# A four-layer graph network on eight Trainium2 cores: ELU of a first-layer head in its own buffer and later in the next head, and one more mask compare a head on VectorE

## The chip, the cores and the metric

One Trainium2 chip, all 8 cores (two dies, cores 0 to 3 and 4 to 7). Each core computes one of eight graphs; no data passes between cores. The metric is device time in microseconds of the slowest core.

## The reference

Per core x is 2048 x 128 and adj 2048 x 2048 with ones at a density of 1/256. Four layers, each x = x + layer(relu(layernorm(x)), adj).

```python
# layer 0: graph attention, H = 8 heads of D = 32, then an output attention of width 128
h   = einsum('bnf,hfd->bhnd', x, W1)
e   = leaky_relu(f1[..., :, None] + f2[..., None, :], 0.2)     # f1, f2: h times the halves of a1
att = softmax(where(adj > 0, e, -9e15))
hp  = elu(einsum('bhij,bhjd->bhid', att, h))                   # heads side by side: xc, 2048 x 256
h2  = xc @ W2; one more masked attention over h2; elu(...) + x
# layer 1: maximum over the neighbours' rows, two products, layer norm, relu
# layer 2: graph attention of 4 heads of 32, slope 0.2, no elu
# layer 3: mean over in-neighbours, two products, leaky_relu 0.1
```

## The kernel before

The 2048 nodes are T = 16 tiles of 128. A (L128) holds the adjacency as bytes, AT (L129) its transpose times 56, so that one byte is an fp8 one. The change lies in the attention heads of layer 0 (`LA`, 8 heads, "first layer") and of layer 2 (`LC`, 4 heads, "middle layer"), which share all code.

The exponential of a leaky relu of a sum is one of two products, according to the sign of the sum. A head therefore sums twice: over neighbours where the sum is positive and over those where it is not. For each tile jb of 128 source nodes, one of 16 steps of a head:

- **Sign.** ScalarE compares the row factors in Rb (broadcast to 128 partitions) with a column factor q and writes a byte mask into a slot of the ring `ours` (L626, 128x2048). In the tiles of `DIRECT` (L108) VectorE makes this mask instead (L934), one step ahead: after masking jb it compares jb + 1.
- **Mask.** VectorE ands the bytes with AT as 128x512 integers (L929). In tiles that are not in `WHOLE` (L109) it also writes the complement, "other" (L928).
- **Products.** TensorE adds into PSUM, 16 times with two matmuls (L1331 to L1343). In a whole tile the first matmul takes the mask and 132 columns (L1335) and the second the plain adjacency and 66 (L1337): the complement is had by subtraction, with a negated copy of V. In a split tile both take 66 columns, on mask and complement (L1340, L1342).

The ring has RING = 8 slots: sign n waits until TensorE is done with tile n - 8 (L625), as does a compare of VectorE (L933). Each engine runs its own written order; the numbers `END_AT`, `EXP_AT`, `ELU_AT`, `SPLIT_AT`, `ROUND_AT`, `LIST_AT` (L79 to L83) say behind which step jb the other work of a head stands:

- VectorE, jb 2: finish_head of the head before (L841): waits for its last matmul, empties PSUM in two halves into Zs (L851, L852, which let TensorE begin the next head half by half, L1331), joins the two sums, divides, and in the first layer writes the minimum with 0 into xc (L865); in the middle layer it adds to X (L863).
- ScalarE, jb 6 (first layer): elu_exp (L604), the exponential of that minimum in place (L607). VectorE, jb 4: elu (L867), max(o, 0) + E into xc (L872), o still in Zs.
- VectorE, jb 5: split of the next head's factors, part 0, into Zs (L830, L831). ScalarE, jb 9: rounded (L609), which rounds Zs to half precision (L614) and waits for part 0. VectorE, jb 11 and 12: parts 1 and 2 (L835, L839).
- VectorE, jb 7 (first layer): list_tile (L899), the indices of a tile's neighbours for layer 1, by repeated maxima of eight from keys that GpSimd writes (L493).

Vbuf's two halves (V) alternate between heads; Rb's two rows likewise, loaded by the SP queue one head ahead. Before the heads GpSimd adds Hn to X (L496, semaphore `with_rows`); Hn is not read by the heads and is written again by the next layer norm. After the last first-layer head VectorE makes one more list, finishes, and TensorE starts the output attention from xc.

```python
                        if jb not in DIRECT[L]:
                            wait(act, s["pe"], n + 1 - RING)
                            act.activation(ours[n % RING].bitcast(I8), Rb[:, u, :], ACT.Sign,
                                           bias=q[:, jb, h:h + 1], scale=-1.0).then_inc(s["sg"], 1)
```

Of the kernel before, what the change touches and what calls it, by code (L numbers as in the profile page):

```python
# [6 lines left out]
ALU = mybir.AluOpType  # L7
ACT = mybir.ActivationFunctionType
# [6 lines left out]
P = 128  # L15
# [42 lines left out]
def wait(eng, s, value):  # L58

    if value > 0:  # L60
        eng.wait_ge(s, value)


def build(nc, x, adj, W1, a1, W2, a2, Wself, bself, Wneigh, bneigh, gamma, beta, WC, aC, W3, B3, out):
    _, N, F = x.shape
    T = N // P
    LA = Layer("gat_heads", W1.shape[0], W1.shape[2], 1)
    LB = Layer("gat_out", 1, F, W1.shape[0] * W1.shape[2] // P)
    LC = Layer("gat_mid", 4, WC.shape[1] // 4, 1)
# [6 lines left out]
    PAIRS, QUADS = T // 2, T // 4  # L76
    assert len(ROOM) == T and max(ROOM) == LIST

    END_AT, EXP_AT, ELU_AT = 2, 6, 4  # L79
    MEAN_AT, MEAN_EXP_AT, MEAN_ELU_AT = 1, 3, 4  # L80
    SPLIT_AT = (5, 11, 12)
    ROUND_AT = (9,)
# [22 lines left out]
    GOTS = 6  # L105
    GATHERED = [sum(ROOM[t % GOTS:t + 1:GOTS]) for t in range(T)]

    DIRECT = {LA: (6, 13), LC: (3, 8, 13)}  # L108
    WHOLE = {LA: [t for t in range(T) if t % 5 != 2], LC: [t for t in range(T) if t % 4 != 1]}  # L109

    HALVES = 2 * T
    FIRST, BESIDE, LATER = range(0, 2), range(2, 2 + PAIRS), range(2 + PAIRS, HALVES)
# [8 lines left out]
    with ExitStack() as ctx:  # L121
        def sb(name, shape, dt=F32):
            return ctx.enter_context(nc.sbuf_tensor(name, shape, dt))

        def sem(name):
            return ctx.enter_context(nc.semaphore(name))
# [4 lines left out]
        Hn = sb("Hn", [P, T, F])  # L131
# [6 lines left out]
        Zs = sb("Zs", [P, T * 2 * LA.C])[:, :]  # L138
# [32 lines left out]
        d = sb("d", [P, T, 8])  # L171
# [3 lines left out]
        rden = sb("rden", [P, T])  # L175
# [18 lines left out]
        xc = xcbuf[:, :].rearrange("p (t c) -> p t c", t=T)  # L194
# [6 lines left out]
        rows8 = Rb[:, 1, 0:KEYS * F].rearrange("p (k f) -> p k f", k=KEYS)  # L201
        more = Rb[:, 1, KEYS * F:(KEYS + 1) * F]

        mean = hsum[:, 0:LA.H * LA.C].rearrange("p (h c) -> p h c", c=LA.C)[:, :, 0:LA.D]
        meanT = big[:, 2, 0:HIDDEN].rearrange("p (k i) -> p k i", i=P)
        mean_row = big[:, 2, HIDDEN:HIDDEN + F + 2]
# [56 lines left out]
        def WH(L):  # L263
# [28 lines left out]
        S = {L: {k: sem(f"{L.name}_{k}") for k in (  # L292
            "T",
            "hT",
            "W",
            "ev",
            "v",
            "cb",
            "exp",
            "row",  # L300
# [23 lines left out]
        with_rows = sem("with_rows")  # L324
# [229 lines left out]
        def _(act):  # L554
# [48 lines left out]

            def elu_exp(h):  # L604
                act.wait_ge(S[LA]["pv"], h * POST[LA] + MINNED)
                E = xc[:, :, h * LA.D:(h + 1) * LA.D]
                act.activation(E, E, ACT.Exp).then_inc(S[LA]["e"], 1)  # L607

            def rounded(L, h, k):  # L609

# [6 lines left out]
            def heads(L):  # L617
                s = S[L]
                for h in range(L.H):
                    u = h % 2  # L620
                    rows_arrived(act, L, h)
                    for jb in range(T):
                        n = h * T + jb
                        if jb not in DIRECT[L]:
                            wait(act, s["pe"], n + 1 - RING)  # L625
# [62 lines left out]
            for g, tiles in enumerate(BANK_TILES):  # L688
                for t in range(tiles.start, tiles.stop):
                    at = (t - tiles.start) * LB.C  # L690
# [46 lines left out]
        def _(dve):  # L737
# [103 lines left out]
            def finish_head(L, h, v):  # L841
                s, C, D = S[L], L.C, L.D
                z = Zs.rearrange("p (t g c) -> p t g c", t=T, g=2)
                zn = Zs.rearrange("p (n c) -> p n c", c=C)
                g0, zt = z[:, :, 0, :], z[:, :, 1, :]
                o = zt[:, :, 0:D]
                Rh = Rc[:, h * T:(h + 1) * T]
                acc = ps[:, :, :].rearrange("p b (n x) -> p (b n) x", n=4)
                dve.wait_ge(s["pe"], (h + 1) * T)
                for half in (slice(0, T), slice(T, 2 * T)):  # L850
                    v(dve.tensor_copy(zn[:, half, :], acc[:, half, C:2 * C]))  # L851
                    v(dve.scalar_tensor_tensor(zn[:, half, :], zn[:, half, :], 1.0 / LOW, acc[:, half, 0:C], ALU.mult, ALU.add))  # L852
                if L is LA and h == LA.H - 1:
                    mv(dve.tensor_copy(mean_flat.rearrange("p (h d) -> p h d", d=D), mean))
                v(dve.scalar_tensor_tensor(zt, zt, math.exp(-GQ), Rh.rearrange("p (t o) -> p t o", o=1).broadcast_to([P, T, C]), ALU.mult, ALU.mult))
                v(dve.tensor_tensor(zt, zt, g0, ALU.add))

                v(dve.tensor_tensor(rden[:, :], zt[:, :, D], lone[:, :], ALU.add))
                v(dve.reciprocal(rden[:, :], rden[:, :]))
                v(dve.tensor_tensor(o, o, rden[:, :].rearrange("p (t o) -> p t o", o=1).broadcast_to([P, T, D]), ALU.mult))  # L860
                if L is LC:
                    at = slice(h * D, (h + 1) * D)
                    v(dve.tensor_tensor(X[:, :, at], X[:, :, at], o, ALU.add))  # L863
                else:
                    v(dve.tensor_scalar(xc[:, :, h * D:(h + 1) * D], o, 0.0, None, ALU.min))  # L865

            def elu(L, h, v):  # L867

                E = xc[:, :, h * L.D:(h + 1) * L.D]
                o = Zs.rearrange("p (t g c) -> p t g c", t=T, g=2)[:, :, 1, 0:L.D]  # L870
                dve.wait_ge(S[L]["e"], h + 1)
                v(dve.scalar_tensor_tensor(E, o, 0.0, E, ALU.max, ALU.add))  # L872

            mv = Chain(dve, mean_v)

# [36 lines left out]
            def heads(L):  # L912
# [3 lines left out]
                for h in range(L.H):  # L916
                    for jb in range(T):
                        n = h * T + jb
                        A32 = AT[:, jb, :].bitcast(I32)
                        mine, other = ours[n % RING], theirs[n % RING]  # L920
                        if jb in DIRECT[L]:
                            dve.wait_ge(s["ds"], h * len(DIRECT[L]) + DIRECT[L].index(jb) + 1)
                        else:
                            signs += 1
                            dve.wait_ge(s["sg"], signs)

                        if jb not in WHOLE[L]:
                            dve.scalar_tensor_tensor(other, mine, ALL_BITS, A32, ALU.bitwise_xor, ALU.bitwise_and)  # L928
                        dve.tensor_tensor(mine, mine, A32, ALU.bitwise_and).then_inc(s["p"], 1)  # L929
                        if jb + 1 in DIRECT[L]:  # L930

# [12 lines left out]
                        if jb == END_AT and h > 0:  # L944
                            finish_head(L, h - 1, v)
                        if jb == ELU_AT and h > 0 and L is LA:
                            elu(L, h - 1, v)
# [6 lines left out]
                if L is LA:  # L954
                    list_tile(LISTS_2[0])
                finish_head(L, L.H - 1, v)
                if L is LA:
                    elu(L, L.H - 1, v)
# [5 lines left out]
            f = Chain(dve, w_fold)  # L964
# [41 lines left out]
            v = Chain(dve, S[LA]["v"])  # L1006
# [57 lines left out]
            c = Chain(dve, gchain)  # L1064
# [20 lines left out]
            v = Chain(dve, S[LB]["v"])  # L1085
# [32 lines left out]
            v = Chain(dve, s["pv"])  # L1118
# [19 lines left out]
            g = M["sage"]  # L1138
# [61 lines left out]
            v = Chain(dve, S[LC]["v"])  # L1200
# [15 lines left out]
            v = Chain(dve, pool_v)  # L1216
# [22 lines left out]
        def _(pe):  # L1239
# [76 lines left out]
            def heads(L):  # L1316
# [3 lines left out]
                for h in range(L.H):  # L1320
                    pe.wait_ge(s["sa"], (h + 1) * ROUNDED)
                    pe.wait_ge(s["sv"], (h + 1) * SPLITS)
                    for jb in range(T):
# [4 lines left out]
                        for i in range(T):  # L1328
# [4 lines left out]
                            two = ps[:, i // 2, i % 2 * 256:(i % 2 + 1) * 256].rearrange("p (g x) -> p g x", g=2)[:, :, 0:Gc]  # L1333
                            if jb in WHOLE[L]:
                                pe.matmul(two, mine[:, at], v[:, Gc:3 * Gc],  # L1335
# [180 lines left out]
```

## Time and profile before

| | us |
|---|---|
| median of 3 runs | 961.71 (959.15 to 962.44) |
| the profiled execution's own time | 960.76 |
| its span, slowest core (core 1) | 958.8 |
| busy in the span: TensorE / VectorE / ScalarE / GpSimd | 500.4 / 602.0 / 432.3 / 265.1 |
| first-layer heads, core 1, first sign to last elu | 95.3 to 349.2 |
| middle-layer heads, first sign to last PSUM copy | 781.0 to 896.5 |

Times in the trace are microseconds from the span's start. PE is TensorE, DVE VectorE, ACT ScalarE, POOL GpSimd. "PEclk" is the granted clock of TensorE as a share of 2.4 GHz. L numbers are lines of the kernel before. An instruction's length includes its filling and draining, so consecutive ones of an engine can overlap in the list by some 0.08 us.

### The profile page before, as it was taken

To read this page: it belongs to the slowest core of one execution; us is meant where nothing else is said; L and a number is where in the kernel's file an instruction comes from. 1 tells how busy PE (TensorE), PEld (TensorE's weight loads), DVE (VectorE), ACT (ScalarE), POOL (GpSimd) and SP (SyncE) were. 2 spreads that over 40 slices of the span, in tenths; PEclk is the share of its full clock that TensorE was granted. 3 is DMA by queue.
4 is the path that set the end of the run, shared out by engine and by line. 5 is a ranking of instruction groups with operands and counts; after the bars stand their busy time and mean duration, and the time that the engine had idled before them with its cause. 6 is when DMAs were issued, how large, how long until landed. Compare 5 with 4: busy or idle time off the path is not lost.

```text
span 958.8 us, 17704 instructions; the slowest of 8 cores (933.0 to 958.8 us)
## 1 busy us (share of the span) xinstructions
PE 500.4 (52%) x7721; PEld 474.2 (49%) x7721; DVE 602.0 (63%) x1243; ACT 432.3 (45%) x381; POOL 265.1 (28%) x236
## 2 busy tenths in 40 slices
PE   1466687777878767867430000000012258978398
PEld 0355687776877766867330000000012258978387
DVE  2668788898889977999540221111103858998655
ACT  1676999998899821000320000000000359889222
POOL 3101101111011122456027777778830000000000
PEclk9976799999999988998775555555555568988799
DMA  8594011101110000000021212111120021000001
GB/s 253 161 335 142 1 46 46 46 2 46 46 46 2 3 1 1 1 3 8 0 69 55 55 52 55 55 52 47 44 67 0 0 90 46 26 23 2 1 8 38
DMA packets 20578, 47.32 MB, mean 49 GB/s; under 512 B 7041, under 2 KB 13122, under 8 KB 16914
## 3 DMA queue, kind: packets, MB, share of 16 engines
q1 hardware_dynamic: 14706, 35.14, 11.4%
q0 software_dynamic: 5792, 11.03, 4.3%
q8 instruction: 61, 1.00, 0.4%
q14 instruction: 19, 0.16, 0.1%
HBM read 42.70 MB, written 3.45 MB: 48 GB/s over the span
## 4 chain that ended last, share of the span: by engine, by line
DVE 31%; PE 24%; POOL 17%; ACT 12%; issue 9%; DMA 4%; another core or an unknown queue 2%; SPq 0%; DVEq 0%; ACTq 0%
POOL big L530 15%; ACT big L626 8%; PE ps L1335 7%; DVE cand L903 4%; PE ps L1337 3%; PE ps L1471 3%; DVE big L1093 3%; DVE big L929 3%; PE ps L1420 2%; DMA Agg<-in_adj 2%; DVE Zs L852 2%; DVE Zs L851 2%; DVE stats L740 1%; DVE big L934 1%
## 5 line engine op out<-in xcount | busy, mean ns | idle before, releaser
L626 ACT ACTIVATE big<-Rb,q 128x2048 int8<-128x2048 f32 x164 | 312.6, 1987 | 1.2 <-PE ps L1342 1.1
L1335 PE MATMUL ps<-Vbuf,big 128*128 128x132 f16 x2432 | 247.1, 230 | 76.9 <-DVE big L929 47.9
L1335 PEld LDWEIGHTS ps<-Vbuf,big 128*128 128x128 fp8e4 x2432 | 233.3, 102 | 83.3 <-DVE big L929 43.3
L1337 PE MATMUL ps<-Vbuf,AT 128*128 128x66 f16 x2432 | 244.8, 200 | 0.0
L1337 PEld LDWEIGHTS ps<-Vbuf,AT 128*128 128x128 fp8e4 x2432 | 229.4, 102 | 0.0
L530 POOL DMA_INDIRECT big<-table,listbuf x149 | 148.4, 996 | 81.3 <-DMA listbuf<-lists 41.4
L493 POOL TENSOR_TENSOR Agg<-A,iota 128x2048 f16<-128x2048 fp8e4 x16 | 62.1, 3880 | 313.0 <-DVE cand L903 268.5
L1155 DVE TENSOR_REDUCE xcbuf<-big 128x128 f32<-128x1280 f32 (+10 forms) x16 | 34.4, 2152 | 169.7 <-DMA big<-table,listbuf 169.7
L929 DVE TENSOR_TENSOR big<-big,AT 128x512 int32<-128x512 int32 x192 | 125.7, 686 | 19.1 <-ACT big L626 17.8
L1440 PE MATMUL ps<-ident,Agg 128*128 128x128 f32 x16 | 3.6, 387 | 217.7 <-DVEq L1183 217.7
L702 ACT ACTIVATE Vbuf<-ps 128x512 f32<-128x512 f32 x8 | 4.7, 596 | 243.6 <-PE ps L1440 227.3
L1440 PEld LDWEIGHTS ps<-ident,Agg 128*128 128x128 f32 x16 | 2.9, 205 | 217.9 <-DVEq L1183 217.9
L1420 PE MATMUL ps<-WHbuf,big 128*128 128x129 f32 x512 | 65.0, 291 | 20.1 <-DVE big L1093 20.1
L1420 PEld LDWEIGHTS ps<-WHbuf,big 128*128 128x128 f32 x512 | 63.3, 206 | 21.8 <-DVE big L1093 18.3
L1342 PE MATMUL ps<-Vbuf,big 128*128 128x66 f16 x640 | 46.6, 197 | 0.0
L1340 PE MATMUL ps<-Vbuf,big 128*128 128x66 f16 x640 | 46.6, 197 | 0.0
L691 ACT ACTIVATE big<-ps,rden 128x128 f32<-128x128 f32 x16 | 4.9, 411 | 87.1 <-DVE rden L1125 87.1
L903 DVE MAX8 cand<-Agg 128x8 f32<-128x256 f16 x128 | 43.3, 410 | 0.0
L1340 PEld LDWEIGHTS ps<-Vbuf,big 128*128 128x128 fp8e4 x640 | 42.8, 100 | 0.0
L1342 PEld LDWEIGHTS ps<-Vbuf,big 128*128 128x128 fp8e4 x640 | 42.7, 100 | 0.0
L1353 PE MATMUL ps<-identb,A 128*128 128x128 bf16 x256 | 25.8, 276 | 32.3 <-ACT A L648 20.0
L1471 PE MATMUL ps<-WHbuf,A 128*128 128x257 f16 x256 | 32.2, 280 | 16.2 <-DVE WHbuf L1214 16.2
(238 smaller groups left out, 833.6 us busy)
## 6 DMA issues: line engine op xcount, KB each, us to landing
Rb<-rrows SPq DMA_DIRECT2D x12, 1024.0 KB, 5.4
xcbuf<-in_adj SPq DMA_DIRECT2D x8, 1024.0 KB, 10.8
Agg<-in_adj SPq DMA_DIRECT2D x4, 1024.0 KB, 10.9
Vbuf<-in_adj SPq DMA_DIRECT2D x4, 1024.0 KB, 10.4
big<-table,listbuf POOLq DMA_INDIRECT x149
table<-Hn SPq DMA_DIRECT2D x4, 256.0 KB, 3.3
out<-X SPq DMA_DIRECT2D x8, 128.0 KB, 1.8
big<-in_L_gnn_a SPq DMA_DIRECT2D x1, 256.0 KB, 3.3
```

What stands on the lines that cost most here:

```text
L493: pool.tensor_tensor(key[:, t % 2, :], A8[:, t, :], iota[:, :], ALU.mult).then_inc(keyed, 1)
L530: pool.indirect_dma_start(out=G[t][:, k, :], out_offset=None, in_=table, in_offset=bass.IndirectOffsetOnAxis(ap=idx_sorted[:, t, k:k + 1], ...
L626: act.activation(ours[n % RING].bitcast(I8), Rb[:, u, :], ACT.Sign, bias=q[:, jb, h:h + 1], scale=-1.0).then_inc(s["sg"], 1)
L903: ins = dve.max(cand[:, k * KEYS:(k + 1) * KEYS], key[:, t % 2, k * SEG:(k + 1) * SEG])
L929: dve.tensor_tensor(mine, mine, A32, ALU.bitwise_and).then_inc(s["p"], 1)
L1155: dve.tensor_reduce(Agg_sorted[:, t, :], G[t].rearrange("p k f -> p f k"), AX, ALU.max).then_inc(agg_done, 1)
L1335: pe.matmul(two, mine[:, at], v[:, Gc:3 * Gc], start=jb == 0 and i % 2 == 0, stop=jb == T - 1, skip_group_check=True)
L1337: ins = pe.matmul(two[:, 0, :], A_turned[:, jb, at], v[:, 0:Gc], start=False, stop=jb == T - 1, skip_group_check=True)
L1340: pe.matmul(two[:, 1, :], mine[:, at], v[:, 2 * Gc:3 * Gc], start=jb == 0 and i % 2 == 0, stop=jb == T - 1, skip_group_check=True)
L1342: ins = pe.matmul(two[:, 0, :], other[:, at], v[:, 0:Gc], start=False, stop=jb == T - 1, skip_group_check=True)
L1420: ins = pe.matmul(ps[:, i // LB.per_bank, c0:c0 + LB.width], tiles_P[jb % len(tiles_P)][:, i * P:(i + 1) * P], rhs, start=(jb == 0 and i % ...
L1471: ins = pe.matmul(ps[:, 4 + n % 4, 0:PARTS * F + 1], A8[:, k, n * P:(n + 1) * P], PS3[:, k, 0:PARTS * F + 1], start=k == 0, stop=k == T - 1)
```

## The change

Six places. The head's output goes straight into its columns of xc; the minimum and the exponential go into a contiguous buffer of their own, E_head, that lies in Hn (so VectorE first waits, once, for GpSimd's addition that reads Hn). ScalarE's exponential moves from step 6 to step 9 and VectorE's elu from step 4 to step 10. In the first layer tile 1 joins tiles 6 and 13 among those compared by VectorE, and the split tiles are 2 and 9 instead of 2, 7 and 12. In the middle layer VectorE compares tiles 3, 7, 10, 13 instead of 3, 8, 13.

```diff
-    END_AT, EXP_AT, ELU_AT = 2, 6, 4
+    END_AT, EXP_AT, ELU_AT = 2, 9, 10
...
-    DIRECT = {LA: (6, 13), LC: (3, 8, 13)}
-    WHOLE = {LA: [t for t in range(T) if t % 5 != 2], LC: [t for t in range(T) if t % 4 != 1]}
+    DIRECT = {LA: (1, 6, 13), LC: (3, 7, 10, 13)}
+    WHOLE = {LA: [t for t in range(T) if t % 7 != 2], LC: [t for t in range(T) if t % 4 != 1]}
...
+        E_head = Hn[:, :, :].rearrange("p t f -> p (t f)")[:, 0:T * LA.D].rearrange("p (t d) -> p t d", t=T)
...
             def elu_exp(h):
                 act.wait_ge(S[LA]["pv"], h * POST[LA] + MINNED)
-                E = xc[:, :, h * LA.D:(h + 1) * LA.D]
-                act.activation(E, E, ACT.Exp).then_inc(S[LA]["e"], 1)
+                act.activation(E_head, E_head, ACT.Exp).then_inc(S[LA]["e"], 1)
...
-                v(dve.tensor_tensor(o, o, rden[:, :].rearrange("p (t o) -> p t o", o=1).broadcast_to([P, T, D]), ALU.mult))
+                at = slice(h * D, (h + 1) * D)
+                heads_out = xc[:, :, at] if L is LA else o
+                v(dve.tensor_tensor(heads_out, o, rden[:, :].rearrange("p (t o) -> p t o", o=1).broadcast_to([P, T, D]), ALU.mult))
                 if L is LC:
-                    at = slice(h * D, (h + 1) * D)
                     v(dve.tensor_tensor(X[:, :, at], X[:, :, at], o, ALU.add))
                 else:
-                    v(dve.tensor_scalar(xc[:, :, h * D:(h + 1) * D], o, 0.0, None, ALU.min))
+                    if h == 0:
+                        dve.wait_ge(with_rows, 1)
+                    v(dve.tensor_scalar(E_head, heads_out, 0.0, None, ALU.min))
 
             def elu(L, h, v):
 
-                E = xc[:, :, h * L.D:(h + 1) * L.D]
-                o = Zs.rearrange("p (t g c) -> p t g c", t=T, g=2)[:, :, 1, 0:L.D]
+                heads_out = xc[:, :, h * L.D:(h + 1) * L.D]
                 dve.wait_ge(S[L]["e"], h + 1)
-                v(dve.scalar_tensor_tensor(E, o, 0.0, E, ALU.max, ALU.add))
+                v(dve.scalar_tensor_tensor(heads_out, heads_out, 0.0, E_head, ALU.max, ALU.add))
```

## Rows read from the trace of the kernel before

**Rows 1.** Cores: span and mean granted clock of the slowest and quickest

```profile
core 1: 958.8 us, clock 0.778
...
core 5: 933.0 us, clock 0.787
```

**Rows 2.** Busy times by stretch, core 1: length, PE, PEld, DVE, ACT, POOL, clock, DMA

```profile
191.00:221.60 30.60, 23.84 (x512) 23.18 (x512) 27.41 (x53) 28.21 (x17) 3.85 (x1) 0.94 0.10 37
204.27:205.23 0.96, 0.96 (x36) 0.96 (x33) 0.96 (x5) 0.96 (x2) 0.85 (x1) 1.00 0.08 17
208.83:211.40 2.57, 2.57 (x32) 2.57 (x33) 2.57 (x5) 2.57 (x2) 0.00 (x0) 0.52 0.00 0
330.09:331.53 1.44, 1.44 (x32) 1.44 (x33) 1.44 (x3) 1.44 (x2) 0.00 (x0) 1.00 0.00 0
814.80:843.00 28.20, 22.95 (x512) 22.57 (x512) 24.95 (x39) 25.78 (x15) 0.00 (x0) 0.94 0.11 40
```

**Rows 3.** VectorE in order of time, first layer: start, length, instruction [idle before it]

```profile
130.09 0.70 DVE L851 COPY Zs<-ps 128x528 f32<-128x528 f32 x1
...
187.17 0.69 DVE L929 TENSOR_TENSOR big<-big,AT 128x512 int32<-128x512 int32 x1 [0.73 <-ACT big L626]
189.07 0.69 DVE L928 SCALAR_TENSOR_TENSOR big<-big,AT 128x512 int32<-128x512 int32 x1 [1.20 <-ACT big L626]
...
190.96 0.71 DVE L851 COPY Zs<-ps 128x528 f32<-128x528 f32 x1 [0.60 <-PE ps L1337]
...
198.31 0.69 DVE L872 SCALAR_TENSOR_TENSOR xcbuf<-Zs,xcbuf 128x512 f32<-128x512 f32 x1
...
208.05 2.53 DVE L929 TENSOR_TENSOR big<-big,AT 128x512 int32<-128x512 int32 x4
...
313.34 0.71 DVE L851 COPY Zs<-ps 128x528 f32<-128x528 f32 x1 [0.68 <-PE ps L1337]
```

**Rows 4.** TensorE in order of time: first matmul of tile 8, heads 3 and 7

```profile
208.83 0.23 PE L1335 MATMUL ps<-Vbuf,big 128*128 128x132 f16 x1 [3.44 <-DVE big L929]
...
330.09 0.23 PE L1335 MATMUL ps<-Vbuf,big 128*128 128x132 f16 x1 [3.03 <-DVE big L929]
```

**Rows 5.** ScalarE in order of time, first layer: signs behind the rounding, the exponential

```profile
113.61 20.91 ACT L626 ACTIVATE big<-Rb,q 128x2048 int8<-128x2048 f32 x11
...
197.10 0.63 ACT L607 ACTIVATE xcbuf<-xcbuf 128x512 f32<-128x512 f32 x1 [2.38 <-DVE xcbuf L865]
```

**Rows 6.** VectorE in order of time, middle layer

```profile
809.21 0.69 DVE L929 TENSOR_TENSOR big<-big,AT 128x512 int32<-128x512 int32 x1 [1.04 <-ACT big L626]
811.10 0.69 DVE L928 SCALAR_TENSOR_TENSOR big<-big,AT 128x512 int32<-128x512 int32 x1 [1.20 <-ACT big L626]
...
812.99 0.69 DVE L929 TENSOR_TENSOR big<-big,AT 128x512 int32<-128x512 int32 x1 [0.60 <-ACT big L626]
...
814.79 0.70 DVE L851 COPY Zs<-ps 128x528 f32<-128x528 f32 x1
...
826.05 1.27 DVE L934 TENSOR_SCALAR big<-Rb,q 128x2048 uint8<-128x2048 f32 x1
827.36 0.69 DVE L929 TENSOR_TENSOR big<-big,AT 128x512 int32<-128x512 int32 x1
...
871.31 0.70 DVE L851 COPY Zs<-ps 128x528 f32<-128x528 f32 x1
...
896.49 0.71 DVE L851 COPY Zs<-ps 128x528 f32<-128x528 f32 x1 [6.42 <-PE ps L1337]
```

**Rows 7.** ScalarE in order of time, middle layer: signs of heads 0 and 1, a rounding

```profile
797.73 24.90 ACT L626 ACTIVATE big<-Rb,q 128x2048 int8<-128x2048 f32 x13
824.96 1.13 ACT L614 ACTIVATE Vbuf<-Zs 128x1056 f16<-128x1056 f32 x1 [2.33 <-DVE Zs L831]
```

**Rows 8.** Busy times by stretch, core 0: two tiles of its last first-layer head

```profile
328.49:333.76 5.27, 5.27 (x64) 5.27 (x65) 5.24 (x8) 5.15 (x3) 0.00 (x0) 0.50 0.00 0
```

**Rows 9.** VectorE in order of time, core 1, behind the gathers of layer 1

```profile
731.82 0.69 DVE L1147 TENSOR_TENSOR xcbuf<-ps,xcbuf 128x512 f32<-128x512 f32 x1 [28.78 <-remote]
```

## The prediction

> **What bounds the kernel now.** I read the cores first [rows 1]: core 1, the slowest, spans 958.8 us, core 5, the quickest, 933.0. The profiled execution took 960.76 us, so 1.96 us lie outside the span; it is 0.95 us under the median of the three runs, 961.71. Every sum below is made against the 960.76 and core 1. Then the stretches [rows 2]: in a first-layer head of 30.6 us ScalarE is busy 28.21, VectorE 27.41, TensorE 23.84; in a middle-layer head of 28.20 us they are busy 25.78, 24.95 and 22.95. Three engines are nearly level, so busy shares decide nothing; the question is which wait ends last.
>
> I count inside a head from F, the start of the first PSUM copy in finish_head (L851), because it waits for the previous head's last matmul. In the first layer F is at 130.09, 190.96 and, six intervals after the first, 313.34 [rows 3]: 30.54 on average.
>
> Where does such an interval go? VectorE runs unbroken from 190.96 to the mask of tile 8 at 208.05. TensorE has stood for 3.44 us when it starts tile 8 at 208.83 [rows 4], and from there its eight tiles run to the next F. Tile 8 takes 2.57 us at a granted clock of 0.52 (the 1.2 GHz level); a whole tile at 1.00 (2.4 GHz) takes 1.44, a split one 0.96 [rows 2]. So one loop sets the interval: VectorE, then TensorE partly cold, then VectorE. Inside it VectorE also waits 0.73 and 1.20 us for signs and 0.60 for TensorE [rows 3], and ScalarE stands 2.38 us in front of the exponential, held by finish_head [rows 5].
>
> In the middle layer F is at 814.79 and, two intervals on, at 871.31: 28.26 each; the end's copy is at 896.49 [rows 6]. Just before F VectorE waits 1.04, 1.20 and 0.60 us, each time for ScalarE. ScalarE has itself waited 2.33 us for the split, rounds at 824.96 [rows 7], and must then give eight signs (tiles 10, 11, 12, 14, 15, 0, 1, 2) at 20.91/11 = 1.90 us [rows 5] before VectorE can mask tile 2, compare tile 3 and finish. ScalarE's chain is the bound there.
>
> **The change, first layer.**
> 1. ELU. Its instructions stay in number and size. Its new wait for GpSimd's row addition costs nothing: GpSimd does that before the keys, and the first list comes in head 0. What moves is place: the 0.72 us of L872 (198.31) leave the path before tile 8 and come behind mask 10, where TensorE has a queue. ScalarE meets the exponential after sign 9, not 6; behind it are queued the rounding and the signs from 10 on. By F+6.2 the minimum is there (before, the exponential began at 197.10). Sign 8 needs the ring slot of tile 0 and sign 9 that of tile 1; these end near F+3.7 and F+5.1, so sign 9 ends near F+7.6 and the exponential waits for nothing. Late next is the rounding: it needs the split, which VectorE ends at F+10.4. That stall takes over, some 2 us, and it has slack (point 4).
> 2. Tile 7 leaves the split tiles, 12 becomes whole and 9 split: one L928 less a head. Four masks in a row take 2.53 us [rows 3], each starting 0.60 after the last, so 0.60. TensorE gets a tile of 1.44 for one of 0.96, +0.48, ahead of the list, where it waits anyway; if that cover were gone it would be 0.48 a head.
> 3. Tile 1 is compared on VectorE. A compare and the mask that uses it start 1.31 apart (826.05, 827.36 in [rows 6]). A sign of 1.90 leaves ScalarE.
> 4. The walk. Three stalls lie in an interval. A mask starts 0.07 or so before the last one's end when nothing holds it, so from start to start the stalls are 0.80, 1.30 and 0.65. VectorE's work is 30.60 - 2.75 = 27.85; less 0.60, plus 1.31: 28.55. TensorE: mask 8 starts 0.72 + 0.60 = 1.3 earlier, at F+15.8, and tile 8 0.78 later, F+16.55. Tiles 8 to 12 run on; tile 13 waits for its mask (behind the compare and the last split) until F+23.65; three tiles later it is F+27.95, and the copy can start at F+28.15. ScalarE: rounding done at F+11.5, seven signs (10, 11, 12, 14, 15, 0, 2) end at F+24.8, wanted at F+27.4. So VectorE becomes the bound at 28.55, with 0.4 to spare for TensorE: **-2.0 an interval, -12.0 for six**.
> 5. First head: ScalarE's chain sets it, and signs 1 of both heads leave. The signs behind the rounding began at 113.61 [rows 5]; now at 111.7. Six of them later, at 123.1, sign 0 is there; mask 0.60, compare 1.31, mask 0.60, two of split tile 2 1.20: F at 126.8 instead of 130.09, -3.3. Last head: the ELU and the L928 give 1.3, and TensorE ends its tiles together with VectorE's second list, so no more.
>
> **The clock in the gap.** Tile 7 is now whole: mask 6 at F+10.4, tile 6 at F+11.2, tile 7 over at F+14.0; the gap before tile 8 shrinks from 3.44 to about 2.5 us. Does the clock still fall? After 3.44 it did; after 3.03 in the last head core 1 stayed at 1.00 (tile 8 in 1.44), while core 0 after the same 3.03 ran 5.27 us at 0.50 [rows 2, 4, 8]. I take two of six heads of the slowest core with a fall. A fall adds some 1.1 us to TensorE's 28.15, so 29.25, or 0.7 over VectorE's 28.55: **+1.4**. The Trainium skill, "TensorE: Matmul & The Clock Gate", section "HAM oscillation — how this bites in real kernels", says that matmuls which come in bursts with waits between can drop back to the slow clock at every burst. By that rule each head would still fall; that is rival A.
>
> **The change, middle layer.** Compares of 3, 7, 10, 13 for 3, 8, 13: one more L934, one sign less, and that behind the rounding. ScalarE: rounding done at F+11.2, seven signs end at F+24.5, then mask 2 and compare 3 (0.60 + 1.27): 26.35. VectorE: 28.26 less its stalls (1.12, 1.30, 0.68 from start to start) is 25.16, plus 1.31: 26.47. TensorE: starts at F+1.6, works 22.95 [rows 2], waits 0.8 for mask 13: F+25.35. So -1.8 for each of two intervals. First head: signs behind the rounding begin at 797.73 [rows 7]; seven end at 811.0 instead of 812.9, -1.9. The last head's 25.18 belong to TensorE, which VectorE awaits for 6.42 us [rows 6]: 0. **Sum -5.5.**
>
> **Bounds.** A compare costs between its own length, 1.27, and the 1.31 to its mask [rows 6]; over eight intervals that is 0.3 us. Strided xc as the product's output and the contiguous minimum and exponential aren't in the trace; nearest is L872, which reads Zs and writes xc in 0.69 as any 128x512 operation of two tensors does [rows 3]. If the pitch cost or saved a third of that on one instruction a head it would be 2 us in all; I take 0.
>
> Sum: -3.3 -12.0 -1.3 +1.4 -5.5 = -20.7; 960.76 - 20.7 = **940.0 us**.
>
> **Rivals.**
> A. The clock falls in every head's gap. For it: the 3.44 gaps and core 0's 3.03. Against it: core 1's 3.03. Six intervals of 29.25 instead of 30.54 give -7.7, the last head -0.5, the rest as above: -3.3 -7.7 -0.5 -5.5 = -17.0, **944**.
> B. The first layer's gain is lost in the gathers. For it: the cores end 25.8 us apart [rows 1], and core 1's VectorE waits 28.78 us behind the gathers for what the profile calls remote [rows 9], so a wait there may not be the core's own. Against it: nothing in them waits for a fixed time. Only 5.5 stay: **955**.
> C. It doesn't do what it says: VectorE was the bound already, its stalls echoes of its own lateness, and the compares take what they free. For it: VectorE works without a break for 17 us a head. Against it: three stalls in every head. No interval moves: **960**.
> D. Slower: TensorE denser but colder. If the 1.2 GHz level held from tile 8 to 15, seven whole tiles of 2.63 and a split one of at most 1.8 make 20.2, and the copy comes at F+36.95 instead of 28.55, +8.4 a head. Two such heads give 957, the third decides: 3 x 8.4 = 25.2, **965**. For it: core 0's 5.27 us at 0.50 [rows 8]. Against it: those are two tiles of eight.
>
> **How the numbers follow.** Forecast 0.62, A 0.18, B 0.08, C 0.05, D 0.07. The forecast's own range is 936 to 944 (all heads warm -1.4; compare and pitch +-2; runs 959.15 to 962.44). The range goes on over A and half the way to B, and below for middle heads that start warm: 933 to 950. A measurement can tell about 0.3% (2.9 us) from nothing: faster 0.88 (forecast, A, B), same 0.05 (C), slower 0.07 (D).
>
> **What would show it.** Right: F intervals near 28.5 in the first layer and 26.5 in the middle; no wait of VectorE for signs of tiles 1 and 2 in first-layer heads; ScalarE standing 2 us before L614 and not before the exponential; a gap of 2.5 us before tile 8 and tile 8 in 1.44; the middle layer's waits of 1.04, 1.20 and 0.60 gone. Wrong: intervals of 29.2 with tile 8 at 2.6 (A); heads as forecast but a longer way between the layers (B); intervals of 30.5 (C); VectorE waiting for TensorE before F behind slow tiles (D).

## The result and the profile after

The changed kernel takes 938.43 us (median of 5 runs, 936.91 to 952.48), the kernel before in the same session 959.48 (957.84 to 962.44): a ratio of 0.9765 [0.9734, 0.9796]; here and below the ratios leave out slow executions, such as the one of 952.48. The profiled execution took 938.61 us. Its core 1 is again the slowest: 936.6 us against 958.8 [rows 1], 22.2 less. In the changed file the lines lie two further down: masks L931 (before L929), complement L930 (L928), compare L936 (L934), matmuls L1337 and L1339 (L1335, L1337), minimum L868 (L865), elu L874 (L872); L607, L614, L626, L851 are the same.

The page: busy times, then the shares of the chain that ended last. VectorE does 7 us more than before, ScalarE 22 less.

```profile
PE 492.8 (53%) x7721; PEld 466.4 (50%) x7721; DVE 609.2 (65%) x1247; ACT 410.3 (44%) x369; POOL 265.1 (28%) x236
...
DVE 40%; POOL 17%; PE 17%; issue 9%; ACT 8%; DMA 5%; another core or an unknown queue 2%; SPq 0%; DVEq 0%; ACTq 0%
```

Busy times by stretch, core 1, columns as in [rows 2]: a head with a clock fall, one without, tiles 8, 9 and 10 of the first, the same tiles of the second, a middle-layer head. A "fall" is here and below a head whose tiles 8 and 9 ran in part or wholly at a granted clock of 0.50.

```profile
181.88:211.16 29.28, 24.13 (x512) 23.59 (x512) 27.91 (x53) 27.10 (x17) 3.85 (x1) 0.94 0.16 54
211.16:239.61 28.45, 22.75 (x512) 22.07 (x512) 27.83 (x52) 25.52 (x15) 3.85 (x1) 1.00 0.07 21
198.42:200.21 1.79, 1.79 (x33) 1.79 (x33) 1.79 (x4) 1.79 (x2) 0.00 (x0) 0.78 0.00 0
200.21:201.97 1.76, 1.76 (x36) 1.76 (x33) 1.73 (x3) 1.76 (x2) 0.00 (x0) 0.50 0.00 0
201.97:203.81 1.84, 1.84 (x36) 1.84 (x34) 1.84 (x4) 1.84 (x2) 0.00 (x0) 0.76 0.00 0
227.70:229.14 1.44, 1.44 (x32) 1.44 (x33) 1.44 (x3) 1.44 (x2) 0.00 (x0) 1.00 0.00 0
229.14:230.11 0.97, 0.97 (x36) 0.97 (x34) 0.94 (x3) 0.97 (x1) 0.00 (x0) 1.00 0.00 0
230.11:231.55 1.44, 1.44 (x38) 1.44 (x35) 1.44 (x3) 1.44 (x2) 0.00 (x0) 1.00 0.00 0
795.90:822.30 26.40, 21.91 (x512) 21.21 (x512) 25.98 (x41) 23.97 (x15) 0.00 (x0) 1.00 0.11 42
```

VectorE in order of time, core 1: the end of two first-layer heads, then the copies at F in the middle layer.

```profile
208.52 0.69 DVE L931 TENSOR_TENSOR big<-big,AT 128x512 int32<-128x512 int32 x1
209.12 0.69 DVE L930 SCALAR_TENSOR_TENSOR big<-big,AT 128x512 int32<-128x512 int32 x1
209.73 0.69 DVE L931 TENSOR_TENSOR big<-big,AT 128x512 int32<-128x512 int32 x1
211.16 0.71 DVE L851 COPY Zs<-ps 128x528 f32<-128x528 f32 x1 [0.75 <-PE ps L1339]
...
237.80 0.69 DVE L931 TENSOR_TENSOR big<-big,AT 128x512 int32<-128x512 int32 x1
238.41 0.68 DVE L930 SCALAR_TENSOR_TENSOR big<-big,AT 128x512 int32<-128x512 int32 x1
239.01 0.68 DVE L931 TENSOR_TENSOR big<-big,AT 128x512 int32<-128x512 int32 x1
239.61 0.70 DVE L851 COPY Zs<-ps 128x528 f32<-128x528 f32 x1
...
795.92 0.70 DVE L851 COPY Zs<-ps 128x528 f32<-128x528 f32 x1
...
822.29 0.70 DVE L851 COPY Zs<-ps 128x528 f32<-128x528 f32 x1
...
848.66 0.70 DVE L851 COPY Zs<-ps 128x528 f32<-128x528 f32 x1
...
873.62 0.71 DVE L851 COPY Zs<-ps 128x528 f32<-128x528 f32 x1 [4.88 <-PE ps L1339]
```

In the head that ends at 239.61 nothing is in brackets: the waits of 0.73, 1.20 and 0.60 us of [rows 3] are gone, and VectorE alone sets the 28.45 us. In the head that ends at 211.16 one wait remains, for TensorE, and the interval is 29.28. In the middle layer no wait stands before F; the intervals are 26.37.

TensorE in order of time, core 1: the first matmul of tile 8 in these two heads, and that of tile 13 in the second. The gap before tile 8 was 3.44 [rows 4].

```profile
198.42 0.23 PE L1337 MATMUL ps<-Vbuf,big 128*128 128x132 f16 x1 [2.36 <-DVE big L931]
...
227.70 0.23 PE L1337 MATMUL ps<-Vbuf,big 128*128 128x132 f16 x1 [2.34 <-DVE big L931]
...
234.82 0.23 PE L1337 MATMUL ps<-Vbuf,big 128*128 128x132 f16 x1 [0.25 <-DVE big L931]
```

ScalarE in order of time, core 1: the exponential and the rounding. The wait moved from the one (2.38 in [rows 5]) to the other, where it has slack.

```profile
189.58 0.61 ACT L607 ACTIVATE Hn<-Hn 128x512 f32<-128x512 f32 x1
...
192.37 1.12 ACT L614 ACTIVATE Vbuf<-Zs 128x1056 f16<-128x1056 f32 x1 [2.18 <-DVE Zs L831]
```

Where the 22.2 us of core 1 came from, by the same marks in both traces:

| stretch | before | after | difference |
|---|---|---|---|
| start to the first sign | 95.26 | 93.31 | -1.95 |
| first sign to first F | 34.83 | 31.68 | -3.15 |
| six first-layer intervals | 183.25 | 172.34 | -10.91 |
| last first-layer head | 27.97 | 26.69 | -1.28 |
| last F to the first middle-layer sign | 439.72 | 440.01 | +0.29 |
| first sign to first F, middle layer | 33.76 | 31.89 | -1.87 |
| two middle-layer intervals | 56.52 | 52.74 | -3.78 |
| last middle-layer head | 25.18 | 24.96 | -0.22 |
| rest | 62.31 | 62.98 | +0.67 |

The three stretches that the change touches in the first layer and the three in the middle layer give -21.2. The others vary without it: over the thirteen profiled executions of this document core 1's start took 93.3 to 95.7 us and its way between the layers 436.0 to 442.3. So the trace tests the sum by stretches better than the total time does.

### The profile page after: what moved, and what is told of

Same layout as the page of the kernel before. It is cut to its first block, busy times and chain, and to the rows that moved or that the text cites. A ratio compares the mean times of both kernels' runs of the same rounds, so it can differ in the third digit from the quotient of the medians.

```text
span 936.6 us, 17707 instructions; the slowest of 8 cores (913.3 to 936.6 us)
## 1 busy us (share of the span) xinstructions
PE 492.8 (53%) x7721; PEld 466.4 (50%) x7721; DVE 609.2 (65%) x1247; ACT 410.3 (44%) x369; POOL 265.1 (28%) x236
## 4 chain that ended last, share of the span: by engine, by line
DVE 40%; POOL 17%; PE 17%; issue 9%; ACT 8%; DMA 5%; another core or an unknown queue 2%; SPq 0%; DVEq 0%; ACTq 0%
POOL big L531 16%; DVE big L931 7%; DVE cand L905 4%; PE ps L1337 4%; DVE big L936 4%; DMA xcbuf<-in_adj 4%; PE ps L1473 3%; ACT big L626 3%; DVE big L1095 3%; PE ps L1422 2%; PE ps L1339 2%; ACT A L648 2%; DVE Zs L852 2%; DVE Zs L851 2%
## 5 line engine op out<-in xcount | busy, mean ns | idle before, releaser
L626 ACT ACTIVATE big<-Rb,q 128x2048 int8<-128x2048 f32 x152 | 289.9, 1989 | 5.4 <-PE ps L1339 4.1
L1337 PE MATMUL ps<-Vbuf,big 128*128 128x132 f16 x2560 | 249.7, 226 | 60.0 <-DVE big L931 35.4
L1337 PEld LDWEIGHTS ps<-Vbuf,big 128*128 128x128 fp8e4 x2560 | 237.7, 99 | 66.2 <-issue 31.1
L1339 PE MATMUL ps<-Vbuf,AT 128*128 128x66 f16 x2560 | 247.5, 196 | 0.0
L1339 PEld LDWEIGHTS ps<-Vbuf,AT 128*128 128x128 fp8e4 x2560 | 235.9, 100 | 0.0
L931 DVE TENSOR_TENSOR big<-big,AT 128x512 int32<-128x512 int32 x192 | 125.4, 688 | 8.2 <-ACT big L626 6.6
L936 DVE TENSOR_SCALAR big<-Rb,q 128x2048 uint8<-128x2048 f32 x40 | 51.2, 1281 | 0.0
L1355 PE MATMUL ps<-identb,A 128*128 128x128 bf16 x256 | 23.4, 260 | 33.6 <-ACT A L648 22.8
L1342 PE MATMUL ps<-Vbuf,big 128*128 128x66 f16 x512 | 38.7, 199 | 1.2 <-DVE big L931 1.2
L1355 PEld LDWEIGHTS ps<-identb,A 128*128 128x128 fp8e4 x256 | 20.5, 119 | 36.9 <-issue 27.1
L1344 PE MATMUL ps<-Vbuf,big 128*128 128x66 f16 x512 | 38.7, 200 | 0.0
```

Of the source, the lines that this page charges most:

```text
L936: dve.tensor_scalar(ours[(n + 1) % RING].bitcast(U8), Rb[:, h % 2, :], q[:, jb + 1, h:h + 1], 255.0, ALU.is_gt, ALU.mult).then_inc(s["ds"], 1)
L1337: pe.matmul(two, mine[:, at], v[:, Gc:3 * Gc], start=jb == 0 and i % 2 == 0, stop=jb == T - 1, skip_group_check=True)
L1339: ins = pe.matmul(two[:, 0, :], A_turned[:, jb, at], v[:, 0:Gc], start=False, stop=jb == T - 1, skip_group_check=True)
L1342: pe.matmul(two[:, 1, :], mine[:, at], v[:, 2 * Gc:3 * Gc], start=jb == 0 and i % 2 == 0, stop=jb == T - 1, skip_group_check=True)
L1355: ins = pe.matmul(turned_adj(u)[:, jb, :], A8[:, u // 2, at:at + P], identb[:, :], start=True, stop=True)
```

## The experiments

Ratios are to the kernel before, from runs on the same chip. "Core 1" is the mean of its six first-layer intervals in the profiled execution, "all" the mean of the 48 of the eight cores, and "falls" says in how many of the 48 the clock fell at tile 8 or 9.

| kernel | ratio | core 1 | all | falls | intervals seen |
|---|---|---|---|---|---|
| before | 1 | 30.54 | 30.64 | 42 | 29.84, 30.6, 31.7 |
| only_compare_first | 0.9971 [0.9948, 0.9994] | 30.31 | 30.43 | 43 | 29.05, 30.6 |
| only_split_tiles | 0.9920 [0.9890, 0.9950] | 29.95 | 29.92 | 27 | 29.8 to 30.0 |
| only_elu | 0.9961 [0.9918, 1.0004] | 30.15 | 29.97 | 39 | 28.75, 29.87, 30.8 |
| only_middle | 0.9954 [0.9924, 0.9984] | 30.55 | 30.56 | 46 | middle 26.37 |
| the change | 0.9765 [0.9734, 0.9796] | 28.72 | 28.65 | 12 | 28.45, 29.28 |
| undo_compare_first | 0.9758 [0.9712, 0.9804] | 28.52 | 28.40 | 11 | 28.13, 29.27 |
| undo_split_tiles | 0.9886 [0.9839, 0.9933] | 29.58 | 30.20 | 39 | 29.04, 29.86, 30.8 |
| undo_elu_place | 0.9812 [0.9773, 0.9850] | 29.51 | 29.48 | 31 | 28.57, 29.99 |
| compare_in_two_heads | 0.9735 [0.9688, 0.9782] | 28.52 | 28.42 | 12 | 28.14, 29.27 |
| after_again | 0.9772 [0.9719, 0.9825] | 28.45 | 28.55 | 6 | 28.45, 29.27 |
| late_finish_one_split | 0.9727 [0.9690, 0.9764] | 28.07 | 28.02 | 0 | 27.97 to 28.4 |
| late_finish_all_whole | 0.9725 [0.9684, 0.9766] | 27.41 | 27.51 | 0 | 27.37 to 28.4 |

Several of these intervals of the ratios overlap, and that of only_elu reaches past 1; where two kernels cannot be told apart by time, the argument rests on the intervals in the traces.

**Each part alone on the kernel before.** First the compare of tile 1:

```diff
-    DIRECT = {LA: (6, 13), LC: (3, 8, 13)}
+    DIRECT = {LA: (1, 6, 13), LC: (3, 8, 13)}
```

> The kernel before with tile 1 of every first-layer head compared by VectorE, nothing else. Theory (the walk: an interval is set by VectorE's path to tile 8 and TensorE behind it): VectorE has 27.85 + 1.31 = 29.2 us of work in an interval of 30.6, the path to tile 8 is untouched, so intervals stay at 30.6; only the first head, which ScalarE's chain sets, gets about 3 us shorter. Time about 3 us less, ratio 0.997. Rival (relief of ScalarE is the gain, 1.9 us a head): about 15 us less, ratio 0.984.

The first head became shorter, by 1.4 us on core 1 and by up to 3.2 on others, where about 3 was expected. Of the 48 intervals of the eight cores 42 stayed at 30.25 to 30.61 and one took 31.75; five, without a clock fall, took 29.05. VectorE in order of time, this kernel's core 3, ahead of an F:

```profile
183.35 0.69 DVE L929 TENSOR_TENSOR big<-big,AT 128x512 int32<-128x512 int32 x1
183.96 0.68 DVE L928 SCALAR_TENSOR_TENSOR big<-big,AT 128x512 int32<-128x512 int32 x1
184.56 0.68 DVE L929 TENSOR_TENSOR big<-big,AT 128x512 int32<-128x512 int32 x1
...
186.58 0.71 DVE L851 COPY Zs<-ps 128x528 f32<-128x528 f32 x1 [1.33 <-PE ps L1337]
```

The waits for ScalarE are gone, and one for TensorE stands in their place: with the gap before tile 8 still 3.44, TensorE finishes no earlier. That holds for heads with a fall, 42 of 48 in the kernel before. In its other six TensorE is early and ScalarE sets 29.84 us, and there the compare pays 0.79. Busy times by stretch, such a head of the kernel before (core 2) and one of this kernel (core 1):

```profile
191.16:221.00 29.84, 22.25 (x512) 21.59 (x512) 27.32 (x53) 27.38 (x16) 3.85 (x1) 1.00 0.09 37
...
188.36:217.41 29.05, 22.25 (x512) 21.59 (x512) 28.43 (x53) 24.69 (x15) 3.84 (x1) 1.00 0.10 38
```

ScalarE was the engine with the most busy time in core 1's stretch, 28.21 of 30.60 us [rows 2]. The Trainium skill, "Perfetto Trace Analysis", section "Identifying the Most-Contended Engine", advises to optimize first the engine with the highest occupancy. Here a sign of 1.90 us less on it paid only in the few heads where the clock held; the measurement decides.

Then the split tiles:

```diff
-    WHOLE = {LA: [t for t in range(T) if t % 5 != 2], LC: [t for t in range(T) if t % 4 != 1]}
+    WHOLE = {LA: [t for t in range(T) if t % 7 != 2], LC: [t for t in range(T) if t % 4 != 1]}
```

> The kernel before with split tiles 2 and 9 instead of 2, 7 and 12 in the first layer, nothing else. Theory (the walk): tile 8 comes 0.6 earlier and its gap falls to about 2.4 us, so the clock mostly holds; but ScalarE, still held at the exponential until F+6.1, gives its eight signs behind the rounding only at F+28.6, so intervals are near 29.85 instead of 30.5, set by ScalarE. About 5 us less, ratio 0.995. Rival (the clock in the gap was the loss, 1.1 to 1.5 us a head): intervals near 28.9, about 11 us less, ratio 0.989.

The gap fell to 2.38 us and the intervals of core 1 to 29.83 to 30.01. That the clock would mostly hold missed: 27 of 48 heads had a fall, at a cost of 0.16 us each. VectorE in order of time, core 3, ahead of an F:

```profile
185.54 0.69 DVE L929 TENSOR_TENSOR big<-big,AT 128x512 int32<-128x512 int32 x1 [1.20 <-ACT big L626]
187.43 0.69 DVE L928 SCALAR_TENSOR_TENSOR big<-big,AT 128x512 int32<-128x512 int32 x1 [1.20 <-ACT big L626]
188.04 0.68 DVE L929 TENSOR_TENSOR big<-big,AT 128x512 int32<-128x512 int32 x1
188.80 0.71 DVE L851 COPY Zs<-ps 128x528 f32<-128x528 f32 x1
```

Two waits for signs and none for TensorE: now ScalarE's chain is the bound, a mirror of the run before it. It is the same 29.84 that the kernel before shows in its heads without a fall.

Then the ELU alone (its buffer and the steps 9 and 10 for 6 and 4). The buffer is what allows the move: before, the ELU reads the head's output in Zs, into which VectorE writes the next split at step 5. The buffer without the move was not run on the kernel before.

```diff
-    END_AT, EXP_AT, ELU_AT = 2, 6, 4
+    END_AT, EXP_AT, ELU_AT = 2, 9, 10
...
-                act.activation(E, E, ACT.Exp).then_inc(S[LA]["e"], 1)
+                act.activation(E_head, E_head, ACT.Exp).then_inc(S[LA]["e"], 1)
```

> The kernel before with the buffer E_head and the exponential and ELU behind tiles 9 and 10 alone; compares and split tiles as before. Theory (the walk): the path to tile 8 is 0.72 shorter and ScalarE is no longer held before the exponential, so its eight signs end at F+26.7; the interval is TensorE's, 29.9 where the clock falls in the gap of 2.7 to 2.8 us and 28.8 where it holds. 5 to 11 us less, ratio 0.989 to 0.995. Rival (moving work about inside VectorE's order gives nothing, the compare does it): ratio 0.999 or more.

Two things in this expectation missed. The gap stayed at 3.41 us, and there is a third level of the interval, 30.8. TensorE, then busy times by stretch (tiles 8 and 9), then VectorE at the F that ends this head, core 1:

```profile
235.06 0.29 PE L1337 MATMUL ps<-Vbuf,big 128*128 128x132 f16 x1 [3.41 <-DVE big L931]
```

```profile
235.06:240.33 5.27, 5.27 (x64) 5.27 (x65) 5.24 (x9) 5.27 (x4) 0.00 (x0) 0.50 0.00 0
```

```profile
248.75 0.71 DVE L851 COPY Zs<-ps 128x528 f32<-128x528 f32 x1 [2.75 <-PE ps L1339]
```

The ELU's old place delayed tile 7 and tile 8 alike, so moving it makes both some 0.7 us earlier and the gap no shorter. What shortens the gap, in only_split_tiles by 1.06, is tile 7 being whole: VectorE has one L928 of 0.60 less between masks 6 and 8, and TensorE has 0.48 more to do ahead of the gap. And behind a gap of 3.41 tiles 8 and 9 can run wholly at the low level, in 5.27 us for the 4.42 of the usual fall here, so part of what was gained is given back.

The middle layer alone:

```diff
-    DIRECT = {LA: (6, 13), LC: (3, 8, 13)}
+    DIRECT = {LA: (6, 13), LC: (3, 7, 10, 13)}
```

> The kernel before with tiles 3, 7, 10, 13 compared in the middle layer, nothing else. Theory: ScalarE's chain behind the rounding is one sign shorter; first head 1.9 less, two intervals of 26.45 instead of 28.26, last head unchanged: 5.5 us less, ratio 0.994. Rival (TensorE, cold at the start of each head, takes the bound): intervals 27.5 or more, 3 us less, ratio 0.997.

The intervals are 26.37 on all eight cores, the same as in the whole change: this part acts by itself, and it is simply ScalarE's missing sign. Together the four parts alone give 0.29 + 0.80 + 0.39 + 0.46 = 1.94%; the change gives 2.35%. The intervals of the ratios are wide enough for these to be equal, but the traces tell them apart: over the 48 intervals the three first-layer parts alone save 0.21, 0.72 and 0.67 us, 1.60 in all, and together 1.99 (on core 1 0.23, 0.59 and 0.39, 1.21 in all, and 1.82).

**Each part taken out of the changed kernel.** Without the compare of tile 1 (`DIRECT` of the first layer back to 6, 13):

```diff
-    DIRECT = {LA: (1, 6, 13), LC: (3, 7, 10, 13)}
+    DIRECT = {LA: (6, 13), LC: (3, 7, 10, 13)}
```

> The changed kernel without the compare of tile 1 in the first layer (tiles 6 and 13 as before); all else as changed. Theory: in a steady interval VectorE has 1.31 less (27.15) and ScalarE one sign more behind the rounding, ready at F+26.7, so that mask 2 ends near F+28.0; TensorE ends at F+28.1. Intervals 28.2 where the clock holds, 29.25 where it falls: no longer than with the compare. Only the first head is 3.2 longer. Time 1 to 3 us over the changed kernel, ratio to the kernel before about 0.979. Rival (the relief of ScalarE by one sign is what makes the steady heads short): intervals 30 or more, ratio 0.987.

The ratio cannot be told from the change's. The trace can: first sign to first F is 34.82 us again, 3.14 more than with it, but a steady head without a fall takes 28.13 instead of 28.45. The rival, 30 or more, is out. VectorE, core 1, ahead of such an F:

```profile
214.41 0.69 DVE L930 SCALAR_TENSOR_TENSOR big<-big,AT 128x512 int32<-128x512 int32 x1 [0.79 <-ACT big L626]
215.02 0.68 DVE L931 TENSOR_TENSOR big<-big,AT 128x512 int32<-128x512 int32 x1
215.76 0.71 DVE L851 COPY Zs<-ps 128x528 f32<-128x528 f32 x1
```

Two chains are nearly level there. VectorE waits 0.79 us for a sign; and the copy starts 0.74 us behind the last mask, for 0.60 where nothing holds it (239.01 and 239.61 in the change), so TensorE comes last, 0.14 behind ScalarE's chain. They are some 0.3 and 0.5 us faster than VectorE with the compare. The two parts that are left, the split tiles and the ELU, save 2.24 us an interval together and 0.72 and 0.67 alone. So this part of the change pays in the head that fills the pipeline and costs a little in each that follows.

Without the new split tiles (`t % 5 != 2`):

```diff
-    WHOLE = {LA: [t for t in range(T) if t % 7 != 2], LC: [t for t in range(T) if t % 4 != 1]}
+    WHOLE = {LA: [t for t in range(T) if t % 5 != 2], LC: [t for t in range(T) if t % 4 != 1]}
```

> The changed kernel with split tiles 2, 7, 12 as before. Theory: one L928 more on VectorE, 0.60 later at tile 8 with a gap of 2.7 us: intervals 29.05 where the clock holds (VectorE's bound), near 29.9 where it falls; first and last head 0.6 longer each. About 5 to 7 us over the changed kernel, ratio 0.983 to 0.985. Rival (TensorE's extra whole tile costs what the L928 saves): ratio equal to the changed kernel's, 0.977.

It cost more than was expected: 0.9886, some 11 us over the change for 5 to 7. The gaps are 3.41 us again, or 2.64 where the clock was low already ahead of them, and intervals with the long fall, 30.8, came back, on core 0 in five of six heads. The expectation had neither. Core 1 has no such head, so its mean is 29.58 where that of all cores is 30.20. Yet 9 of the 48 intervals are 29.04, without a fall, and all nine stand behind gaps of 3.41 us. TensorE, then busy times by stretch (tile 8), core 1, in one of them:

```profile
202.60 0.23 PE L1337 MATMUL ps<-Vbuf,big 128*128 128x132 f16 x1 [3.41 <-DVE big L931]
```

```profile
202.60:204.04 1.44, 1.44 (x32) 1.44 (x33) 1.44 (x3) 1.44 (x2) 0.00 (x0) 1.00 0.00 0
```

Without the new steps of the ELU (its buffer kept):

```diff
-    END_AT, EXP_AT, ELU_AT = 2, 9, 10
+    END_AT, EXP_AT, ELU_AT = 2, 6, 4
```

> The changed kernel with the exponential behind tile 6 and the ELU behind tile 4 as before, still in the buffer E_head. Theory: the ELU's 0.72 are back ahead of tile 8, the gap is about 3.1 us; intervals 28.9 where the clock holds and 30.0 where it falls, last head 0.7 longer. About 4 to 8 us over the changed kernel, ratio 0.982 to 0.986. Rival (with ScalarE and VectorE relieved the ELU's place no longer counts): 0.977.

A head without a fall takes 28.57, only 0.12 more than in the change; one with a fall 29.99. And 31 of the 48 intervals of the eight cores have a fall, where in the change 12 of 48 have one. TensorE, core 1, the gap of a head with a fall:

```profile
203.22 0.23 PE L1337 MATMUL ps<-Vbuf,big 128*128 128x132 f16 x1 [2.37 <-DVE big L931]
```

It is as long as in the change; 3.1 had been expected. A fall costs 1.42 us here (28.57 to 29.99) for 0.83 in the change, as tile 8 starts at F+17.27 instead of F+16.54 and leaves TensorE neither a wait at tile 13 nor much slack. So most of what the ELU's place is worth runs through the clock, by the number of falls first and by the cost of one next, and not by way of the gap's length. The number of falls is that of one execution of each kernel (two of the changed one, 12 and 6), and how much of 31 against 12 is chance is not shown.

**A version by head.** The compare of tile 1 only where it pays, in the first two heads:

```diff
+    def direct(L, h):
+        return (1,) + DIRECT[L] if L is LA and h < 2 else DIRECT[L]
```

> The changed kernel with tile 1 compared by VectorE in the first two heads alone, where the first head's chain of ScalarE needs it. Theory: first head as in the changed kernel, steady intervals 28.2 where the clock holds, 29.25 where it falls. About 1 us under the changed kernel, ratio 0.976, no more than its measurement can tell; the intervals of the trace decide. Rival: steady intervals 28.45 or longer.

Median 935.79 us; first heads of 31.7 to 31.9 us and steady heads of 28.14 without a fall: both gains at once, as far as the trace shows. The ratio's interval overlaps the change's.

**Finishing the head before later.** With finish_head at step 4 instead of 2, VectorE has two masks more ready when TensorE comes to the end of the head, and the tiles behind F feed it longer. The changed kernel ran once more beside these two:

> The changed kernel itself, as the yardstick of this call: ratio 0.977, intervals 28.45 and 29.27 in the first layer and 26.37 in the middle layer.

It repeated itself: 28.45 and 26.37, with falls in 6 of 48 intervals.

```diff
-    END_AT, EXP_AT, ELU_AT = 2, 9, 10
+    END_AT, EXP_AT, ELU_AT = 4, 9, 10
...
-    SPLIT_AT = (5, 11, 12)
+    SPLIT_AT = (4, 11, 12)
...
-    WHOLE = {LA: [t for t in range(T) if t % 7 != 2], LC: [t for t in range(T) if t % 4 != 1]}
+    WHOLE = {LA: [t for t in range(T) if t != 9], LC: [t for t in range(T) if t % 4 != 1]}
```

> The changed kernel with finish_head behind mask 4 instead of 2 (so that five masks of the next head lie ready when TensorE may begin it), the split right behind it, and tile 9 the only split tile of the first layer. Theory: VectorE stays the bound with 0.60 less, 27.85; TensorE ends near F+27.0 and a fall of the clock (0.9 to 1.1 us) is covered or nearly so, ScalarE's signs to tile 4 end at F+26.1. Intervals 27.9, at most 28.2 with a fall; middle layer 26.4 as before. 4 to 6 us under the changed kernel, ratio about 0.972. Rival (TensorE's load, one more whole tile, is the bound now): 28.6 or more, no gain.

And the same with no split tile in the first layer at all (`LA: list(range(T))`):

> As late_finish_one_split, with no split tile at all in the first layer: VectorE 27.25 in an interval, TensorE 0.48 more, near 27.5. Intervals 27.5 where the clock holds and 28.5 where it falls; ratio 0.970 to 0.973. Rival: TensorE's denser stretch of whole tiles is the bound and colder: 28.5 or more throughout, ratio 0.977.

TensorE, then busy times by stretch, core 1 of the last kernel (here F to F is from step 4 to step 4):

```profile
199.27 0.23 PE L1337 MATMUL ps<-Vbuf,big 128*128 128x132 f16 x1 [1.61 <-DVE big L931]
...
226.64 0.23 PE L1337 MATMUL ps<-Vbuf,big 128*128 128x132 f16 x1 [1.61 <-DVE big L931]
```

```profile
183.82:211.18 27.36, 23.33 (x512) 22.91 (x512) 26.70 (x51) 26.22 (x16) 3.85 (x1) 1.00 0.13 41
211.18:238.54 27.36, 23.32 (x512) 22.91 (x512) 26.70 (x51) 26.24 (x16) 3.85 (x1) 1.00 0.13 44
```

27.37 an interval, 1.1 less than the best of the change, with a gap of 1.61 and no fall at tile 8 in any of the 48 heads; on some cores the first intervals take up to 28.4. Core 1's last first-layer F is at 319.19, in after_again at 324.00, although with its finish at step 4 it stands two steps later in the head. Against the change in the same session its ratio (0.9725 against 0.9772) lies inside both intervals; that it is faster rests on its intervals in the trace. Its median was 935.56 us beside 939.53, its lowest 932.75 beside 934.89.

## Why the prediction was right, and where it was not

The forecast was 940.0, measured 938.43; by its own account -20.7 us in the stretches the change touches, and the trace shows -21.2. Point by point:

- **The bound moves to VectorE** at 28.55 an interval: 28.45, with no wait shown in the heads without a fall. The stalls' lengths from start to start were right to 0.1.
- **TensorE's walk.** Tile 13 was to wait for its mask until F+23.65: it starts at 234.82, F+23.66, after 0.25 us. Gap of about 2.5: 2.33 to 2.36 in 34 of the 48 heads, 1.1 to 2.2 in the other 14, all of which had the low level of the clock nearer their start.
- **ScalarE.** Some 2 us in front of the rounding: 2.18. Nothing in front of the exponential: as shown. The rounding was to end at F+11.5 and ends at 193.49, F+11.6.
- **The clock.** Two of six heads with a fall, 29.25 each, on the slowest core: two of six, 29.28. Right in number, and not in its working. The term took a fall as 1.1 us, that is tile 8 alone, on TensorE's 28.15. In the trace tile 8 costs only 0.35 more, split tile 9 0.79 and tile 10 0.40: 5.39 us for 3.85, 1.54 in all. Against that stands the wait for mask 13, which the walk itself had and which a fall uses up: tile 13 starts at 206.68, F+24.80, for F+23.66, only 1.14 later. 1.14 on 28.15 is 29.29. So two errors of 0.4 cancelled, and that the term came out is luck. The number of falls was a guess between one row and another. The other cores of the same execution had none to two, and the same kernel had 6 of 48 the next time. The trace of before held more on it than the prediction read: on cores 2, 3 and 7 six gaps of 3.44 us passed without a fall.
- **First heads** -3.3 and -1.9: -3.15 and -1.87. Last first-layer head -1.3: -1.28. **Middle intervals** -1.8 each: -1.89 each, to 26.37 for 26.47. The last middle head was put at 0 and gave 0.22.
- **Pitch** of the operands, taken as 0 between +-2: the product takes 0.692 us and the minimum 0.427, as before; the elu 0.680 for 0.686, the exponential 0.615 for 0.630. All of it is 0.2 us over eight heads.
- **Rival A**, a fall in each head: it fell in 12 of 48, so the rival holds in part. The rule of the Trainium skill that stood beside it ("TensorE: Matmul & The Clock Gate", section "HAM oscillation — how this bites in real kernels": bursts with waits between lose the clock each time) fits most of the gaps of 3.41 to 3.44 us of these kernels (42 of 48 in the kernel before, 32 of 41 in undo_split_tiles), and not those of 2.33 to 2.36 in the change, of which 22 of 34 kept the clock. The waits in that example of the Trainium skill are of some 3 to 5 us, so the prediction stretched the rule when it applied it to a gap of 2.5. **B**, the gain lost in the gathers: core 1's VectorE waits longer there, 30.99 for the 28.78 of [rows 9], and yet the whole way between the layers grew by 0.29 only. **C** and **D** did not come: no interval of the change stayed at 30.5, and no fall at tile 8 or 9 reached past tile 10.

What the prediction's account did not contain: which part of the change earns what. Its walk was of the finished schedule. By its own terms VectorE without the compare has 27.24 us and TensorE 28.15, so the compare makes a steady interval longer; it did not say so. The runs do: in steady heads the compare of tile 1 costs 0.3 us, and the two other parts carry the gain: the split tiles by one L928 less on VectorE (28.45 for 29.04 in heads without a fall) and by the shorter gap with its fewer falls, the ELU's place mostly through the clock. The step that missed in the working is the size of a fall, 1.54 us of TensorE's time for 1.1; the sum came out because the wait for mask 13, which was not taken off, hid the difference.

Open is why the clock falls in one head and not in the next with the same gap, and so why the ELU's place matters for it.

VectorE waiting for `remote` ahead of one row of layer 1, core 1, in order of time (the row of [rows 9]):

```profile
714.24 0.69 DVE L1149 TENSOR_TENSOR xcbuf<-ps,xcbuf 128x512 f32<-128x512 f32 x1 [30.99 <-remote]
```

## What to carry to other kernels

Where three engines are nearly level, walk each engine's written order once around the loop and see which chain comes back last; taking work from the busiest engine alone left the usual interval with a fall at 30.6 here and paid only in 5 heads of 48, and two parts that each end at another chain's bound gained more together (2.24 us an interval in undo_compare_first, against 0.72 and 0.67 alone). Price a part in the fill, the steady heads and the drain separately: the compare of tile 1 gained 3.1 us in the first head and lost 0.3 in each steady one. A gap on TensorE costs more than its length when the clock falls behind it, so count every tile that runs at the low level, not the first alone, and then take off the waits that the delay uses up.

## What was not expected of the hardware

- The clock's fall is not settled by the length of the gap. In the change adjacent heads had 2.36 us with a fall and 2.34 without; falls came in 12 of the 34 heads with gaps of 2.33 to 2.36 and, in the second execution, in 6 of 26. With the ELU back in its old place and gaps of 2.30 to 2.39 us it was 31 of 48. What decides it was not found.
- Nor does a long gap always bring it: in undo_split_tiles 9 of 41 gaps of 3.41 us left it at 1.00, in the kernel before 6 of 48 of 3.44.
- Behind shorter gaps it was never seen at tile 8: not in the 14 heads of the change with gaps of 1.1 to 2.2 us, nor in the 96 of the two kernels with the late finish, whose gaps are 1.62 us at most.
- The low level early in a head can be free. Core 0 of the changed kernel, tile 0 of the head with F at 239.20, then the first matmul of its tile 8:

```profile
240.78:243.49 2.71, 2.18 (x36) 2.04 (x37) 2.61 (x4) 2.51 (x3) 0.00 (x0) 0.84 0.00 0
```

```profile
255.74 0.23 PE L1337 MATMUL ps<-Vbuf,big 128*128 128x132 f16 x1 [1.59 <-DVE big L931]
```

TensorE comes later to the end of tile 7, the gap is 1.59 instead of 2.34, and the interval is 28.45 all the same.

- A fall has two lengths. After 2.36 us the level of 1.2 GHz (0.50) began within tile 8 and ended within tile 10; after the gap of 3.41 us at 235.06 in only_elu both whole tiles 8 and 9 ran at 0.50, 5.27 us, in a head of the 30.8 kind.
